# Two-layer transformer block: order of the first loads and of the slot norm, and the place of the second layer's weight loads

**Profiler page.** The page is one execution under the profiler, slowest core; times in us unless marked ns, Lnnn a source line. Parts: engine busy times, 40 slices in busy tenths (PEclk is TensorE's granted clock), DMA queues, the critical chain, the costliest instruction groups (busy, mean ns, idle before and its releaser), DMA issues.

```text
span 3246.6 us, 62545 instructions
## 1 busy us (share of the span) xinstructions
PE 3103.6 (96%) x23476; PEld 1674.8 (52%) x23476; DVE 2005.2 (62%) x3829; ACT 1632.8 (50%) x3433; POOL 1279.7 (39%) x1223
## 2 busy tenths in 40 slices
PE   4999999999999994999999999999999999999999
PEld 2565555655555652445555554554554554554554
DVE  5666666656666653666666666666666666666664
ACT  2666656556666663444444444444444444444443
POOL 1333333323333321444444444444444444444444
PEclk9999999999999996999999999999999999999999
DMA  4211122221222113332432432432432442432431
GB/s 116 53 50 50 50 59 63 62 50 50 62 50 52 50 47 107 105 96 76 108 103 71 108 104 71 108 105 70 108 103 72 108 107 68 108 107 68 108 105 43
DMA packets 239643, 259.86 MB, mean 80 GB/s; under 512 B 27248, under 2 KB 228080, under 8 KB 230640
## 3 DMA queue, kind: packets, MB, share of 16 engines
q1 hardware_dynamic: 217680, 239.12, 28.1%
q10 hardware_dynamic: 21664, 16.73, 1.7%
HBM read 107.91 MB, written 21.50 MB: 40 GB/s over the span
## 4 chain that ended last, share of the span: by engine, by line
PE 56%; DVE 2%; DMA 1%; SPq 1%; ACT 1%; POOL 0%; issue 0%; DVEq 0%; POOLq 0%; ACTq 0%
PE l_ps_out L1548 9%; PE l_ps_any L1585 7%; PE l_ps_any L1448 6%; PE l_ps_any L1450 6%; PE l_ps_any L1449 6%; PE l_ps_exp L1531 4%; PE l_ps_exp L1533 4%; PE l_ps_any L1591 3%; PE l_ps_any L1506 3%; PE l_ps_sum L1559 2%; PE l_ps_any L1571 2%; PE l_ps_exp L1535 2%; DMA l_spread<-route_scratch 1%; SPq L1089 1%; PE l_ps_any L1511 1%; PE l_ps_any L1442 1%
## 5 line engine op out<-in xcount | busy, mean ns | idle before, releaser
L1161 POOL TENSOR_TENSOR l_hw<-l_hidden,l_spread 128x512 f32<-128x512 f32 x256 | 325.5, 1277 | 761.5 <-DMA l_spread<-route_scratch 200.2
L614 DVE TENSOR_REDUCE neg_max<-ps_any 128x1 f32<-128x384 f32 (+3 forms) x704 | 417.4, 634 | 269.1 <-PE ps_any L728 264.6
L1249 ACT ACTIVATE l_probs<-l_ps_exp 128x512 f32<-128x512 f32 x640 | 376.9, 596 | 377.4 <-PE l_ps_exp L1535 288.0
L501 ACT ACTIVATE probs<-ps_exp 128x512 f32<-128x512 f32 x640 | 349.3, 602 | 155.2 <-PE ps_exp L743 154.5
L442 POOL TENSOR_SCALAR_AFFINE_SELECT probs<-probs 128x512 f32<-128x512 f32 x256 | 159.4, 634 | 597.4 <-ACT probs L501 597.4
L1370 DVE TENSOR_REDUCE l_neg_max<-l_ps_any 128x2 f32<-128x768 f32 (+2 forms) x384 | 316.4, 863 | 86.4 <-PE l_ps_any L1511 86.0
L1531 PE MATMUL l_ps_exp<-l_q_a,l_k_a 128*128 128x512 f16 (+3 forms) x1024 | 306.4, 300 | 0.3 <-ACT l_probs L1249 0.2
L1548 PE MATMUL l_ps_out<-l_probs,l_v 128*64 128x512 f32 (+3 forms) x2048 | 303.1, 438 | 0.0
L1533 PE MATMUL l_ps_exp<-l_q_b,l_k_b 65*128 65x512 f16 (+3 forms) x1024 | 295.4, 300 | 0.0
L726 PE MATMUL ps_any<-k_st,q_st 120*128 120x128 f16 (+3 forms) x1024 | 252.8, 304 | 36.2 <-DMA k_st<-stack_scratch 35.2
L1256 ACT ACTIVATE l_tanh<-l_ps_any 128x512 f32<-128x512 f32 x272 | 162.4, 597 | 208.2 <-PE l_ps_any L1450 113.7
(11 more groups left out here) (234 smaller groups left out, 6276.1 us busy)
## 6 DMA issues: line engine op xcount, KB each, us to landing
l_spread<-route_scratch SPq DMA_DIRECT2D x64, 1024.0 KB, 5.5
l_q_a<-l_q_hi SPq DMA_DIRECT2D x256, 128.0 KB, 2.4
l_q_b<-l_q_lo SPq DMA_DIRECT2D x128, 128.0 KB, 2.4
l_k_a<-l_k_hi SPq DMA_DIRECT2D x128, 128.0 KB, 2.4
l_k_a<-l_k_lo SPq DMA_DIRECT2D x128, 128.0 KB, 2.4
l_k_b<-l_k_hi SPq DMA_DIRECT2D x128, 128.0 KB, 2.4
q_st<-rot_hi SPq DMA_DIRECT2D x64, 128.0 KB
k_st<-rot_hi SPq DMA_DIRECT2D x64, 128.0 KB
```

Of the source, the lines that this page charges most:

```text
L501: nc.scalar.activation(probs[:, n % 2, u], ps_exp[:, (10 * g + u) % 3], ACT.Exp, scale=float(HD0 + DR) ** -0.5).then_inc(exp_done.sem, 1)
L614: nc.vector.tensor_reduce(neg_max[:, n % 2, heads[0]:heads[0] + k, t], src, AX.X, ALU.max, negate=True).then_inc(drained["dve"], 1)
L1161: nc.gpsimd.tensor_tensor(dst, hidden[:, k % 2], spread[:, c % 2, n % CHUNK], ALU.mult).then_inc(hw_ok.sem, 1)
L1249: nc.scalar.activation(probs[:, n % 2, u], ps_exp[:, (5 * p + u) % ST_BANKS], ACT.Exp, scale=float(HD1) ** -0.5).then_inc(exp_done.sem, 1)
```

**Old kernel.**

- time, median of 3 runs (lowest to highest): 3252.53 us (3250.76 to 3253.76)
- profiled execution: its time, its span: 3248.36 us, 3246.6 us
- TensorE matmul busy: 3103.6 us (96%)
- VectorE / ScalarE / GpSimd busy: 2005.2 (62%) / 1632.8 (50%) / 1279.7 us (39%)
- x of batch 0 issued in the first layer: 15.71 us
- TensorE busy in 0 to 20, 20 to 40, 40 to 60, 60 to 80 us: 0.00, 8.11, 8.26, 18.79 us
- TensorE busy in 1240 to 1260, 1260 to 1280, 1280 to 1300, 1300 to 1320 us: 1.92, 3.38, 11.16, 17.53 us
- granted TensorE clock in those eight stretches: 1.00, 1.00, 0.74, 1.00; 0.62, 0.50, 0.60, 1.00

**Reference program.**

```python
xn = _layernorm(x)
x = x + L0_attn(xn) + L0_ffn(xn)   # 16 heads, rotary part shared by the heads;
                                   # soft mixture: 512 slots, 8 experts
xn = _layernorm(x)
x = x + L1_attn(xn) + L1_ffn(xn)   # 16 heads of 64 from a latent kv;
                                   # 16 experts, 8 routed per token, and a shared one

# in L0_ffn
sn = rmsnorm(slot_embeds, slot_norm_gamma)
logits = einsum('bnd,esd->bnes', rmsnorm(xn, norm_gamma), sn)
dispatch, combine = softmax(logits, axis=1), softmax(logits over all slots)
slots = einsum('bnd,bnes->besd', ..., dispatch)
out = combine @ (gelu(slots @ w1 + b1) @ w2 + b2)
```

**Modification.** First layer: x of batch 0 is the first transfer of SyncE's queue, fewer weights follow it there, and the rotary weights, the gammas, the slots and `w_o` go over ScalarE's queue. The slot norm becomes a step of the list, `snT`, eight steps ahead of the first logits. The eight loads of `b2` move from ScalarE's queue to SyncE's, behind the third group's head load of batch 0. The fill of `v_aug` moves from VectorE to GpSimd.

Second layer: thirteen loads (masks, `w_kvd`, the gate, `w_q`, `w_kvu`, `w_g`, `w_out`, the bias) go into buffers that both layers share, one at the end of each of the batches 0 to 12 of the first layer, on ScalarE's queue. `ident` is loaded once. x of batch 0 is the first transfer of the second block. `w_g` is split with the first weights, and the low parts and casts are spread over the first steps; the fill of `k_b` moves to GpSimd.

```diff
@@ layer0_program
-    return [x for x in steps if 0 <= x[1] < batches]
+    steps = [x for x in steps if 0 <= x[1] < batches]
+    first = min(steps.index(x) for x in (("logits_s", 0, 0), ("logits_c", 0, 0)))
+    return steps[:first - 8] + [("snT", 0, 0)] + steps[first - 8:]
@@ layer0
+        loads = [(ident[:], a["ident"]), (w_kvd[:], ...), (w_q[:], ...), (w_k[:], ...),
+                 (cos[:], a["cos"]), (sin[:], a["sin"]), (w_v[:], ...), (mask[:], a["mask"])]
+        act_loads = rope + [(gamma[:], ...), (slot_nat[:], ...), (slot_gamma[:], ...), (w_o[:], ...)]
...
 sp:
+            sp.dma_start(x_in[:], a["L0_attn_x"][0]...).then_inc(x_loaded.sem, 16)
             for dst, src in loads:
                 sp.dma_start(dst, src).then_inc(loaded, 16)
...
+                if name == "load_heads" and (b, n) == (0, 2):
+                    for dst, src in b2_loads:
+                        sp.dma_start(dst, src).then_inc(late_loaded, 16)
 pool:
+            nc.gpsimd.memset(v_aug[:], 0.0).then_inc(prep_pool, 1)
...
+                if name == "snT":
+                    pool.wait_ge(slots_ok, 5)
+                    nc.gpsimd.tensor_tensor(slot_r[:], slot_sm[:], neg_half[:], ALU.pow).then_inc(slot_r_ok, 1)
 act:
+            for dst, src in act_loads:
+                act.dma_start(dst, src).then_inc(act_loaded, 16)
             for dst, src in late_loads:
                 act.dma_start(dst, src).then_inc(late_loaded, 16)
-            act.wait_ge(prep_pe, 1)
-            nc.scalar.activation(snT[:], ps_any[:, 0], ACT.Copy).then_inc(prep_act, 1)
-            act.wait_ge(prep, 13)
-            act.wait_ge(loaded, all_loaded)
...
+                if name == "outT" and b < len(early.loads):
+                    dst, src = early.loads[b]
+                    act.dma_start(dst, src).then_inc(early.loaded, 16)
 dve:
-            nc.vector.memset(v_aug[:], 0.0).then_inc(prep, 1)
-            (slot norm, ident_h and mask_h, ahead of the list)
+                if at == after_scale:
+                    dve.wait_ge(loaded, all_loaded)
+                    dve.wait_ge(act_loaded, all_act)
+                    nc.vector.tensor_copy(ident_h[:], ident[:]).then_inc(prep, 1)
+                    nc.vector.tensor_copy(mask_h[:], mask[:]).then_inc(prep, 1)
+                if name == "snT":
+                    slots_normed()
 pe:
-            pe.wait_ge(prep, 14)
-            (four transposes of slot_n, wait for ScalarE)
+                if name == "snT":
+                    pe.wait_ge(slots_ok, 9)
+                    turned("snT0", [slot_n[:, c] for c in range(4)])
...
+                if name == "r" and b == 0:
+                        pe.wait_ge(act_loaded, all_act)
@@ layer1
+        probs = early.stage[:, 0:10 * T].rearrange("p (s u t) -> p s u t", s=2, u=5)
-        loads = [ masks x4, ident, mask, w_kvd, gate, bias, w_q, w_kvu ]
-        late_loads = [(w_out[:], a["L1_attn_w_out"].rearrange("(k p) d -> p k d", p=P))]
-        for w, name in ((w_g_in, "gate"), (w_u_in, "up"), (w_d, "down")):
+        late_loads = []
+        for w, name in ((w_u_in, "up"), (w_d, "down")):
...
         split_in = [(w_kvd, w_kvd_in), (gate_w, gate_in), (w_q, w_q_in),
-                    (w_kvu[:].rearrange("p c s n -> p c (s n)"), w_kvu_in)]
-        split_late = [(w_g, w_g_in), (w_u, w_u_in)]
+                    (w_kvu[:].rearrange("p c s n -> p c (s n)"), w_kvu_in), (w_g, w_g_in)]
+        split_late = [(w_u, w_u_in)]
 sp:
-            for dst, src in loads:
-                sp.dma_start(dst, src).then_inc(loaded, 16)
+            sp.dma_start(x_in[:], x1_dram[0].rearrange("(t p) d -> p t d", p=P)).then_inc(x_loaded.sem, 16)
 pool:
+            nc.gpsimd.memset(k_b[HD1:P], SHIFT).then_inc(prep_pool, 1)
 act:
-            act.wait_ge(loaded, all_loaded)
+            act.wait_ge(early.loaded, early.all)
 dve:
+            dve.wait_ge(early.loaded, early.all)
+            low_weights(split_in[:3], 0)
...
+                if name == "scale" and b == 0:
+                    low_weights(split_in[3:4], 3)
...
+                if name == "xnT" and b == 0:
+                    casts()
+                    low_weights(split_in[4:], 4)
 pe:
-            pe.wait_ge(loaded, all_loaded)
-            pe.wait_ge(prep, 13)
-            pe.wait_ge(weights_lo, len(split_in))
+            pe.wait_ge(early.loaded, early.all)
...
+                if name in ("lat", "gate", "qk") and b == 0:
+                    pe.wait_ge(weights_lo, len(split_in) - 1)
+                if name == "max" and step[1:] == (0, 0, 0):
+                    pe.wait_ge(weights_lo, len(split_in))
+class Early:
+        self.stage = ctx.enter_context(nc.sbuf_tensor("stage", [P, STAGE], F32))
+        self.loads = [masks x4, mask, w_kvd, gate, w_q, w_kvu, w_g of the experts,
+                      w_g of the shared one, w_out, bias]
```

More of the change, by code:

```diff
@@ L196, in by_act0, with layer0 @@
     name, _, n = step[:3]
-    return name in ("xnT", "xfT", "ckv", "v", "slots", "attnT", "out", "soft_s", "soft_c", "hidden", "turn_max") or (
+    return name in ("snT", "xnT", "xfT", "ckv", "v", "slots", "attnT", "out", "soft_s", "soft_c", "hidden", "turn_max") or (
         name in ("dispatch", "combine") and n % 2 == 0)
-def layer0(nc, a, x1_dram, batches):
+def layer0(nc, a, x1_dram, batches, early):
     with ExitStack() as ctx:
@@ L215, in layer0 @@
         ps_any = ctx.enter_context(nc.psum_tensor("ps_any", [P, RING, T], F32))
-        ident = sb("ident", [P, P])
+        ident = early.ident
         ident_h = sb("ident_h", [P, P], BF16)
@@ L297, in layer0 @@
         banks = Banks(program, filled_by0, emptied_by0, by_act0)
-        loaded, late_loaded, prep, prep_pool, prep_pe, prep_act = [plain(f"l0_{n}") for n in ("loaded", "late", "prep", "prep_pool",
-                                                                                 "prep_pe", "prep_act")]
+        loaded, act_loaded, late_loaded, prep, prep_pool, slots_ok, slot_r_ok = [plain(f"l0_{n}") for n in ("loaded", "act_loaded", "late", "prep", "prep_pool",
+                                                                                 "slots_ok", "slot_r_ok")]
         sp_passed, pool_passed, dve_passed = [plain(f"l0_{n}_passed") for n in ("sp", "pool", "dve")]
@@ L349, in layer0 @@
                                 (1, slice(DR // 2, DR), slice(0, DR // 2)))]
[L350 to L355, removed]
+        loads = [(ident[:], a["ident"]), (w_kvd[:], a["L0_attn_W_kv_down"]), (w_q[:], a["L0_attn_W_q"]),
+                 (w_k[:], a["L0_attn_W_k_up"]), (cos[:], a["cos"]), (sin[:], a["sin"]), (w_v[:], a["L0_attn_W_v_up"]),
+                 (mask[:], a["mask"])]
+        act_loads = rope + [
+            (gamma[:], a["L0_ffn_norm_gamma"].partition_broadcast(P)),
+            (slot_nat[:], a["L0_ffn_slot_embeds"].rearrange("e s d -> (e s) d").rearrange("(m p) d -> p m d", p=P)),
+            (slot_gamma[:], a["L0_ffn_slot_norm_gamma"].partition_broadcast(P)), (w_o[:], a["L0_attn_W_o"])]
         late_loads = [(b1[:], a["L0_ffn_b1"]),
@@ L359, in layer0 @@
                  (w2[:], a["L0_ffn_w2"].rearrange("e (b p) d -> p e b d", p=P))]
-        late_loads += [(b2[S0 * (e % 2):S0 * (e % 2) + S0, e // 2, :], a["L0_ffn_b2"][e].partition_broadcast(S0))
+        b2_loads = [(b2[S0 * (e % 2):S0 * (e % 2) + S0, e // 2, :], a["L0_ffn_b2"][e].partition_broadcast(S0))
                   for e in range(E0)]
-        all_loaded, all_late = 16 * len(loads), 16 * len(late_loads)
+        all_loaded, all_act, all_late = 16 * len(loads), 16 * len(act_loads), 16 * len(late_loads + b2_loads)
+        after_scale = program.index(("scale", 0, 0)) + 1
+        first_max = [x[:3] for x in program].index(("max", 0, 0))
         @block.sync
         def _(sp):
+            sp.dma_start(x_in[:], a["L0_attn_x"][0].rearrange("(t p) d -> p t d", p=P)).then_inc(x_loaded.sem, 16)
             for dst, src in loads:
@@ L370, in _ @@
                 n = which[0]
-                if name == "load":
+                if name == "load" and b:
                     if b:
@@ L458, in _ @@
                 n = which[0]
-                if name in ("xnT", "xfT", "ckv"):
-                    copy(f"{name}{b}", {"xnT": xnT, "xfT": xfT, "ckv": ckvT}[name][:])
+                if name in ("snT", "xnT", "xfT", "ckv"):
+                    copy(f"{name}{b}", {"snT": snT, "xnT": xnT, "xfT": xfT, "ckv": ckvT}[name][:])
                 if name in ("q", "k"):
@@ L466, in _ @@
                 if name == "v":
+                    if b == 0:
+                        act.wait_ge(prep_pool, 3)
                     if b:
@@ L554, in _, with slots_normed @@
-            for name, b, *which in program:
-                n = which[0]
+            def slots_normed():
+                dve.wait_ge(act_loaded, all_act)
+                for b in range(4):
+                    nc.vector.tensor_tensor_reduce(slot_n[:, b], slot_nat[:, b], slot_nat[:, b], 1.0 / D, 0.0, ALU.mult,
```

(90 more changed lines are left out.)

27 lines of the change are left out of this document (10 added, 17 removed).

**Predicted.** With TensorE 96% busy, steady batches left little to win, so gains lay where it stands at each layer's start: 3252.5 - 18 + 2 - 21 + 2 = 3217.5 us, range 3208 to 3229.

**Effect.** Change in run time: -0.21%.

The changed kernel takes 3244.71 us (median of 18 runs, 3237.67 to 3251.10), the kernel before 3251.61 us (18 runs, 3246.54 to 3258.02): ratio 0.9979, 95% interval 0.9971 to 0.9986. It is faster by some 7 us, 0.21%. The prediction was 3217.5 us with a range of 3208 to 3229, so four fifths of the forecast gain of 34 us are missing. The profiled execution took 3244.42 us, with a span of 3242.7 us.

The account below looks back on a forecast made before the run.

Parts of the forecast that it names:

- First scores 18 us earlier: Start of first layer: with x first, rotary matmuls at 16 us, 21 us earlier, less 3 us: 18 us gained.
- the 3 us charged for DMA engines shared with the large weights w1 and w2: First layer, between rotary matmuls and first scores: stack transfers share the DMA engines with w1 and w2, costing 3 us.
- 2 us for the slot norm and the issues of the b2 loads: First layer, among the first scores: slot norm as a 3.5 us VectorE block, with b2 issues, costs 2 us.
- 2 us for the second layer's thirteen early loads, since the head transfers run ahead of their use: During the first layer: the thirteen loads may disturb its transfers a little, costing 2 us.
- The strongest way that it named for a slower kernel: First layer: each of thirteen loads stops TensorE; 13.0 us each gives about 3385 us, 2.7 us each eats the gain.
- 21 us at the border of the layers: Start of second layer: first latent matmul at about 1259.7 us, 18 us earlier, plus the later weight stop: 21 us gained.
- The later stop for splitting the expert weights `w_g` and `w_u`: Second layer, behind the first latent matmul: this stop loses w_g's part, 2.42 us of VectorE.

Follow-up runs that it names:

- all three edits: Changed kernel with early loads at the first dispatch step, b2 behind the second group's row, slot norm ahead of the first max step: 3219.89 us, ratio 0.9901.

**Why the prediction was wrong.**

The main cause: the large early loads were issued at the one moment of a batch when a 4 KB row of maxima, on which the next exponentials wait, goes out as well. Four loads of 0.5 to 1 MB made that row land after 3.6 to 5.5 instead of 1.7 us; TensorE stood, its granted clock fell to half during each stop or right behind it, and 17.0 us were lost in the batches 8 to 12 (10.1 us more of idle time, 6.9 us more of work on the same matmuls). With the same loads at another step of the batch, the large ones 5.2 to 5.8 us behind the row instead of 0.1 us ahead of it, the kernel took 3229.62 us instead of 3244.71, against 3251 before.

- "First scores 18 us earlier": the size came out, 18.8 us (30.72 instead of 49.50 us), partly by luck, as two misses cancelled. The rotary matmuls were expected at 16 and came at 18.38 us, 2.4 us late; the transfers behind them needed 12.3 us as before, so that the 3 us charged for DMA engines shared with the large weights w1 and w2 were not needed.
- "2 us for the slot norm and the issues of the b2 loads": mis-sized, 10.7 us. The slot norm had been costed as VectorE work of 3.5 us. Instead it stopped TensorE between the first maxima and the exponentials, with 6.8 us at half clock around it: 5.2 us. The eight b2 issues held SyncE's queue for 5.0 us while a row of maxima was ready; TensorE waited 3.8 us for it and again had 6.8 us at half clock: 5.5 us. Moved into the idle stretch ahead of the first scores, the slot norm left the lead of 17.8 us whole at the sixth exponential; with b2 issued behind the row, the lead near the end of that group of heads was 13.3 instead of 8.1 us.
- "2 us for the second layer's thirteen early loads, since the head transfers run ahead of their use": this is the step that failed most, 2 against about 17 us. The wait that grew was another: of the 10.1 us that TensorE was idle for longer, 7.9 were for the row of maxima and 1.9 for head transfers. The row cannot run ahead, because it is made just before its use, and the prediction looked only at the head transfers. The strongest way that it named for a slower kernel, loads that stop TensorE, did come about, for 4 of the 13 loads and at about 4 us each.
- "21 us at the border of the layers" (18 at the first matmul of the second layer, the latent one, and the rest behind it): mis-sized. From the first layer's last store to the first latent matmul 14.9 us were won, not 18. x was thought to land in 3 to 4 us and took 7.2, because the block's late loads, 2 MB, were issued at the same instant; with those behind x it landed in 2.7 us and the matmul came another 4.4 us earlier. Another 1.9 us went into GpSimd's power of 4 columns, which gives the norm's reciprocal root: 2.93 instead of 1.04 us, beside VectorE's low part of `w_kvu`. The later stop for splitting the expert weights `w_g` and `w_u` gave 1.7 us of the 2.4 expected: the first matmul on it came 48.4 us behind the start of the block before and 31.7 us after, 16.6 us earlier, where the latent matmul came 14.9 us earlier.
- What is left: from the second layer's first store to the end of the span the changed kernel was 3.2 us longer than the kernel before (1699.8 against 1696.6 us). Much of that is scatter: with the second layer as it was before, and only the first layer changed, that stretch took 1698.5 us, 1.9 us more than in the kernel before itself, and with the changed second layer and the loads moved it took 1698.2 us. The rest was not traced.

Summed over the profiled executions: -18.8 (first scores) + 5.2 (slot norm) + 5.5 (b2) - 0.9 (rest of the first batch) + 17.5 (from the first to the last store) - 14.9 (border) - 0.7 (to the second layer's first store) + 3.2 (the rest) = -3.9 us, the difference of the spans (the medians differ by 6.9). With the first layer's half of the change alone the kernel took 3242.76 us, so that the second layer's half earned nothing: about 15 us won at the border, about 17 lost inside the first layer. With the loads, b2 and the slot norm all moved, the kernel took 3219.89 us, close to what was forecast for the change as it stood.

The Trainium skill says in "DMA: Bandwidth & Descriptors", section "Issuing engines are not separate DMA queues", that transfers issued by ScalarE, SyncE or GpSimd run on the same 16 DMA engines and interleave with each other. The trace agrees: a row issued by SyncE took 5.5 us beside ScalarE's megabyte, 1.7 us without it. Read together with the line of the profile that shows how TensorE's wait in front of the exponentials ends on `q_st<-max_row`, it should have asked for a look at what else is issued in that moment.

**What to carry to other kernels.**

A load that nobody needs soon is not free wherever engines have slack: give it a place in the batch by the smallest transfer that is waited for, not by the spare bandwidth. List the transfers that are made just before their use, and issue bulk behind them and not ahead of them, also where it goes over another engine's queue. What was tried here with loads of 0.5 to 1 MB is 5 to 6 us behind; how close they may come was not. Where the matmul engine is 96% busy, charge a stop with the half-clock stretch that comes with it, here 6.9 us of longer work on 10.1 us of stops; and work that must be done once belongs into a stretch where the engine stands anyway.

**What the runs showed of the hardware.**

- A transfer of 4 KB issued 0.09 us behind one of 1 MB, by another engine, landed after 5.5 us, together with the large one (5.4 us); in most batches without such a load it took 1.7 us, although a load of 256 KB is issued 0.66 us behind it there. Behind 0.5 MB it took 3.6 and 5.2 us. Behind loads of 64 KB or less it took 1.8 to 2.6 us (once 3.2, where it took 3.1 in the kernel before).
- A load of 256 KB took 2.7 us alone and 7.2 us beside 2 MB.
- Stops of TensorE of some 2 to 4 us for a row of maxima, within otherwise busy batches, came with 3.4 or 6.8 us at a granted clock of 0.5, which began during the stop or right behind it. Of shorter ones, 1.5 to 1.9 us, some did (1.6 us at 946.61 us with all three edits) and some did not (1.6 us at 742.27 us in the kernel before).
- GpSimd's power of 4 columns took 1.04 us, and 2.93 us in all six kernels in which VectorE combined two SBUF tensors beside it (2.28 us, from 0.25 us earlier). The Trainium skill, "SBUF — State Buffer", section "SBUF: two separate sides", describes a port pair that the two engines share under an exclusive lock, held for the whole instruction; the trace agrees, as the power ended 0.9 us behind the end of VectorE's instruction, about its own length.
